# Attention of a three-stage kernel: forty equal slots a row instead of twelve and thirty-two

**Profiler page.** How to read it: one execution, slowest core, us unless ns; L and a number is a source line. 1 busy time by engine, 2 the same in 40 slices (tenths; PEclk the granted TensorE clock), 3 DMA queues, 4 the chain that set the end, 5 groups by cost and what they waited for, 6 DMA issues and landing times.

```text
span 2228.4 us, 40162 instructions
## 1 busy us (share of the span) xinstructions
PE 2059.0 (92%) x13232; PEld 1594.5 (72%) x13232; DVE 1522.2 (68%) x5207; ACT 1264.2 (57%) x2948; POOL 1045.1 (47%) x1150
## 2 busy tenths in 40 slices
PE   6999999869899899898998998998999699999998
PEld 5888888856576576675665665765766478888887
DVE  6888888667647657466376375476474368888887
ACT  4555555545846746646756656557556355555554
POOL 3444444443717617527427347257164244444444
PEclk9999999889999999999999999999999799999999
DMA  6111111001002011011011021020010311111110
GB/s 224 57 58 39 46 41 40 18 20 39 11 1 86 6 48 45 1 53 39 1 58 34 1 67 25 1 74 18 1 67 6 125 24 39 39 39 39 39 39 29
DMA packets 72326, 91.17 MB, mean 41 GB/s; under 512 B 6433, under 2 KB 66233, under 8 KB 71097
## 3 DMA queue, kind: packets, MB, share of 16 engines
q1 hardware_dynamic: 61368, 69.39, 9.3%
q0 software_dynamic: 8448, 18.95, 3.0%
q10 hardware_dynamic: 2304, 0.28, 0.1%
HBM read 40.23 MB, written 48.37 MB: 40 GB/s over the span
## 4 chain that ended last, share of the span: by engine, by line
PE 47%; POOL 18%; DVE 17%; issue 13%; ACT 5%; DMA 0%; POOLq 0%; DVEq 0%; ACTq 0%
PE bank L464 9%; PE bank L466 9%; PE bank L465 9%; POOL prob L1335 7%; POOL hs_d L1322 4%; PE bank L667 3%; PE bank L491 3%; PE bank L601 2%; PE bank L642 2%; PE bank L631 2%; PE bank L656 2%; ACT prob L883 2%; DVE xb L1056 2%; DVE st L968 2%; POOL hl L1302 2%
## 5 line engine op out<-in xcount | busy, mean ns | idle before, releaser
L1056 DVE SCALAR_TENSOR_TENSOR xb<-bank,gate,xb 128x256 f32<-128x256 f32 x1024 | 423.9, 477 | 122.8 <-PE bank L466 122.0
L1335 POOL TENSOR_TENSOR prob<-prob,rden 128x512 f32<-128x512 f32 x320 | 348.3, 1090 | 282.1 <-DVE rden L1186 278.5
L1302 POOL TENSOR_TENSOR hl<-hf,hh 128x512 fp32r<-128x512 f32 x256 | 330.5, 1299 | 232.8 <-ACT hh L758 223.9
L1168 DVE CUSTOM_DVE_ANT_0 prob<-bank,mask 128x256 f32<-128x256 f32 x512 | 197.0, 421 | 263.3 <-PE bank L631 259.3
L757 ACT ACTIVATE hf<-bank,b1s 128x512 f32<-128x512 f32 x256 | 176.5, 689 | 338.1 <-PE bank L466 330.7
L883 ACT ACTIVATE prob<-prob,nmax 128x256 f32<-128x256 f32 x512 | 255.8, 501 | 135.2 <-DVE nmax L1168 134.2
L464 PE MATMUL bank<-w_hi,hh 128*128 128x256 f32 x1024 | 295.9, 289 | 22.6 <-POOL hl L1302 20.4
L1322 POOL DMA_INDIRECT hs_d<-yr,place x128 | 130.5, 1019 | 361.0 <-DVE place L1149 339.9
L465 PE MATMUL bank<-w_hi,hl 128*128 128x256 f32 x1024 | 290.3, 284 | 0.0
L466 PE MATMUL bank<-w_lo,hh 128*128 128x256 f32 x1024 | 290.2, 283 | 0.0
L642 PE MATMUL bank<-ident,prob 128*128 128x128 f32 x1280 | 209.3, 288 | 50.2 <-POOL prob L1335 48.0
(11 more groups left out here) (165 smaller groups left out, 4333.3 us busy)
## 6 DMA issues: line engine op xcount, KB each, us to landing
xb<-in_L_attn_x SPq DMA_DIRECT2D x16, 512.0 KB, 4.0
x_d<-xb SPq DMA_DIRECT2D x16, 512.0 KB, 2.9
x<-x_d SPq DMA_DIRECT2D x8, 1024.0 KB, 5.6
x_d<-x SPq DMA_DIRECT2D x8, 1024.0 KB, 4.4
xb<-x_d SPq DMA_DIRECT2D x16, 512.0 KB, 3.9
out<-xb SPq DMA_DIRECT2D x16, 512.0 KB, 2.9
hrow<-hs_d SPq DMA_DIRECT2D x16, 257.0 KB, 2.7
w_d<-w_hi SPq DMA_DIRECT2D x2, 1024.0 KB
```

The lines of the kernel that those rows point to most:

```text
L1056: dve.scalar_tensor_tensor(out=x, in0=bank[ob][:, (t % 2) * D:(t % 2 + 1) * D], scalar=gate[:, k % 2, t, e:e + 1], in1=x, op0=ALU.mult, op ...
L1168: ins = dve.tensor_tensor_reduce(prob[j % NP][:, h, :], bank[g % NS][:, 0:KEYS], mask[:, which, :], -1.0, 3e38, ALU.add, ALU.min, nmax[:, ...
L1302: pool.tensor_tensor(hl[i % NH][:, :], hf[i % NH][:, :], hh[i % NH][:, :].bitcast(F32), ALU.subtract).then_inc(s_hl)
L1335: pool.tensor_tensor(prob[j % NP][:, :, :], prob[j % NP][:, :, :], rden[:, j % 4, :].unsqueeze(2).broadcast_to([P, 2, KEYS]), ALU.mult).th ...
```

**Starting point.**

| | before |
|---|---|
| time, median of 3 (us) | 2230.57 (2229.94 to 2231.97) |
| the profiled execution's time / span (us) | 2230.17 / 2228.4 |
| PE busy | 2059.0 us, 92% |
| PEld busy (weight loads, overlap PE) | 1594.5 us, 72% |
| DVE busy | 1522.2 us, 68% |
| ACT busy | 1264.2 us, 57% |
| POOL busy | 1045.1 us, 47% |

**Computes.**

```python
# x: 8 rows of 1024 tokens x 256; the stages around attention are layernorm + 8-expert top-2 FFN
x = x + 0.5 * ffn(layernorm(x))
x = x + attn(layernorm(x))
x = x + 0.5 * ffn(layernorm(x))

def attn(x):                       # gamma_h, wq_h, wkv_h, wo_h, ln_g, ln_b, wqkv_l, wo_l, rt_q, rt_kv
    xl = (x - mu) / sqrt(var + 1e-05) * ln_g + ln_b
    q, k, v = split(xl @ wqkv_l, 3)              # 8 heads of 64
    # light: windows of 64 queries look at their own and both neighbour windows
    light_out = softmax(mask(q * scale @ k.T)) @ v  @ wo_l
    # heavy: the 256 tokens of a row with the highest score x @ rt_q (queries), x @ rt_kv (keys)
    sel = argsort(x @ rt)[-256:]
    hq, (hk, hv) = rms(x[sel_q]) @ wq_h, split(rms(x[sel_kv]) @ wkv_h, 2)
    heavy_out = scatter(softmax(hq * scale @ hk.T) @ hv @ wo_h)
    return light_out + heavy_out
```

**Patch.** A row now has 40 slots, one per item, heavy ones last. Every job, statistic, dot, rank piece and scatter of row b is put at a slot counted from the row's first item by a small function; negative numbers lie in the row before. The projections are reordered (K, Q, V of the first half of the tokens, then of the second half), the waits of scores and values are made finer to match, and of row 0 the statistics, the normalisations and half of the dots go into the last FFN groups. Within a slot TensorE's order is as before: first job, turn, second job, scores, third job, values, the rest. Cut to its core:

```diff
-LEAD, B_SLOTS = 4, 32
-A_SLOTS = LEAD + 8
-HADD = 11
-SLOTS = A_SLOTS + B_SLOTS
+LIGHT, SLOTS = 32, 40
...
         def slots():
-            for b in range(ROWS + 1):
-                for a in range(SLOTS if b < ROWS else A_SLOTS + 16):
-                    yield b, a
...
+            return range(-SLOTS, SLOTS * ROWS + 16)
+
+        def is_item(u):
+            return 0 <= u < SLOTS * ROWS
+
+        TAIL = SLOTS * ROWS - 8
+
+        def due(u, slot_of, count):
+            return [(b, i) for b in range(ROWS) for i in range(count) if slot_of(b, i) == u]
+
+        def on(first, *steps):
+            return tuple(itertools.accumulate(steps, initial=first))
+
+        QKV_AT = (on(-20, 2, 1, 2), on(-14, 2, 1, 2), on(-8, 2, 1, 2, 1), on(0, 1, 2, 1), on(6, 1, 1, 2), on(11, 1, 2, 1))
+        QKV_AT = tuple(itertools.chain(*QKV_AT))
+
+        def qkv_slot(b, i):
+            return SLOTS * b + QKV_AT[i]
+        def zt_slot(b, i):
+            return SLOTS * b + (-28, -26, -23, -21)[i]
+        def stat1_slot(b, q):
+            return SLOTS * b - 38 + q // 2
+        def y_slot(b, q):
+            return SLOTS * b - 35 + q // 2
+        def stat2_slot(b, q):
+            return SLOTS * b - 33 + q // 2
+        def z_slot(b, q):
+            return SLOTS * b - 31 + q // 2
+        def dot_slot(b, t):
+            return SLOTS * b - 29 + t
+        def srow_slot(b, i):
+            return SLOTS * b - 21 + i // 2
+        def yr_slot(b, t):
+            return SLOTS * b - 13 + t
+        def rank_slot(b, i):
+            if b == 0:
+                return i - 10 if i < 10 else (i - 10) // 2
+            return SLOTS * b - 19 + i * 26 // 32
+        def place_slot(b, r):
+            return SLOTS * b + ((3, 11) if b == 0 else (-6, 7))[r]
+        def scatter_slot(b, i):
+            r, t = divmod(i, T)
+            return place_slot(b, r) + 1 + t
+        def token_slot(b, i):
+            return SLOTS * b + (20 if b == 0 else 17)
+        def ga_slot(b, r):
+            return SLOTS * b + (21 if b == 0 else 18) + r
+        def hp_slot(b, i):
+            return SLOTS * b + (23 + i if b == 0 else 20 + 2 * i)
+        def hadd_slot(b, kk):
+            return SLOTS * (b + 1) + 8 + 3 * kk
...
             def project(b, i):
-                if i == 0:
-                    pe.wait_ge(s_xll, 4 * b + 4)
-                    if b == 0:
-                        pe.wait_ge(s_wlo, 7)
+                if i in (0, 12, 13):
+                    pe.wait_ge(s_xll, 4 * b + {0: 2, 12: 3, 13: 4}[i])
...
-                    if t == 0 and hp == 0:
-                        pe.wait_ge(*left(("qkv", b, 24)))
-                        pe.wait_ge(*left(("qkv", b, 23)))
+                    if hp == 0 and t in (0, 3, 4):
+                        pe.wait_ge(s_qkv, 25 * b + {0: qkv_with(0, 0), 3: qkv_with(1, 1), 4: qkv_with(0, 1)}[t])
...
+                if hp == 0 and t < T:
+                    pe.wait_ge(s_qkv, 25 * (n // 10) + qkv_with(2, t + 1))
...
             for k in range(GROUPS):
                 ffn_group(k, GROUPS - 1)
-                if k in (12, 13):
-                    for q in range(TG):
-                        attn_stats1(k - 12, q)
-                if k in (14, 15):
-                    for q in range(TG):
-                        attn_stats2(k - 14, q)
-            for i in range(2 * T):
-                dot(0, i // 2, i % 2)
...
+                    if k in (12, 13) and 2 <= s < 6:
+                        attn_stats1(k - 12, s - 2)
+                    if k in (14, 15) and 2 <= s < 6:
+                        attn_stats2(k - 14, s - 2)
+                    if k == 15 and 2 <= s < 10:
+                        dot(0, (s - 2) // 2, s % 2)
...
+                if u == TAIL + 7:
                     ffn_stats(GROUPS)
...
+                if u in (TAIL + 9, TAIL + 10):
+                    ffn_norm(GROUPS, u - TAIL - 9)
...
+            if u in (TAIL + 10, TAIL + 11):
+                jobs += [("T", GROUPS, u - TAIL - 10)]
+            if u == TAIL + 12:
                 jobs += [("lg", GROUPS, 0)]
```

More of the change, by code:

```diff
@@ L1 @@
+import itertools
 from contextlib import ExitStack
@@ L232, in ffn_first @@
             return [("T", k, 0), ("T", k, 1), ("lg", k, 0)]
[L234 to L242, removed]
-        def slots():
-            for b in range(ROWS + 1):
-                for a in range(SLOTS if b < ROWS else A_SLOTS + 16):
-                    yield b, a
@@ L250, in item_back @@
[L250 to L279, removed]
+        def slots():
+            return range(-SLOTS, SLOTS * ROWS + 16)
@@ new lines, in token_slot, with attn_jobs @@
+        def token_slot(b, i):
[6 more added lines that the diff above has]
+            return SLOTS * (b + 1) + 8 + 3 * kk
+        def attn_jobs(u):
+            jobs = [("qkv", b, i) for b, i in due(u, qkv_slot, 25)]
+            jobs += [("srow", b, i) for b, i in due(u, srow_slot, 4)]
+            jobs += [("zt", b, i) for b, i in due(u, zt_slot, 4)]
+            jobs += [("ga", b, r) for b, r in due(u, ga_slot, 2)]
+            jobs += [("hp", b, i) for b, i in due(u, hp_slot, 6)]
+            if u in (TAIL + 10, TAIL + 11):
+                jobs += [("T", GROUPS, u - TAIL - 10)]
+            if u == TAIL + 12:
@@ L280, in attn_jobs @@
                 jobs += [("lg", GROUPS, 0)]
-            j = item_back(b, a, 6)
-            if j is not None and j % HP == HP - 1:
-                jobs += [("op", tile_at(j)[0], 0)]
+            if is_item(u - 6) and (u - 6) % HP == HP - 1:
+                jobs += [("op", tile_at(u - 6)[0], 0)]
             return jobs
@@ L294, in heavy_tile @@
             return n % 10 >= T
-        def row_jobs0():
-            return [("zt", 0, i) for i in range(4)]
         job_no = {}
@@ L305, in build @@
                     job_no[job] = len(job_no)
[L306 to L309, removed]
+        for u_ in slots():
+            for job in attn_jobs(u_):
                 job_no[job] = len(job_no)
@@ L342, in left, with qkv_at, qkv_with @@
             return (s_ho, ST * (x // 10) + x % 10 - T + 1) if heavy_tile(x) else (s_x2, light_before(x + 1))
+        def qkv_at(i):
+            g, k = (0, i) if i < 13 else (1, i - 13)
+            if k < 8:
+                return g, 1 - k // 4, k % 4
+            return g, 2, k - 8 + 5 * g
+        def qkv_with(kind, n):
+            if kind < 2:
+                return (8, 21)[n] if kind == 0 else (4, 17)[n]
+            return 9 + n if n < 5 else 17 + n
         NR = 17
@@ L350, in light_before @@
             return n // 10 * T + min(n % 10, T)
-        def rank_pieces(a):
-            upto = (0, 0, 5, 11, 17, 19, 21, 23, 25, 27, 29, 31, 32)
-            return range(upto[a], upto[a + 1]) if a < A_SLOTS else ()
         def rank_count(b, r, t, half):
@@ L554, in project @@
             def project(b, i):
-                if i == 0:
-                    pe.wait_ge(s_xll, 4 * b + 4)
-                    if b == 0:
-                        pe.wait_ge(s_wlo, 7)
+                if i in (0, 12, 13):
+                    pe.wait_ge(s_xll, 4 * b + {0: 2, 12: 3, 13: 4}[i])
+                if i == 0 and b == 0:
+                    pe.wait_ge(s_wlo, 7)
                 tb = claim(("qkv", b, i))
+                g, kind, n = qkv_at(i)
                 for c in range(C):
-                    if i < 16:
-                        g, kind, ch = i // 8, i // 4 % 2, i % 4
-                        w0, cols = kind * INNER + ch * P, HALO + g * NG
+                    if kind < 2:
+                        w0, cols = kind * INNER + n * P, HALO + g * NG
                         ins = mm3(bank[tb][:, :], [w[:, c, w0:w0 + P] for w in wqkv_s], [w[:, c, cols:cols + NG] for w in xt],
@@ L566, in project @@
                     else:
-                        w0 = (i - 16) * P
+                        w0 = n * P
                         ins = mm3(bank[tb][:, :], [w[:, c, w0:w0 + P] for w in xt], [w[:, c, 2 * INNER:3 * INNER] for w in wqkv_s],
@@ L607, in heavy_project, with scores @@
                 ins.then_inc(s_full)
-            def scores(b, a):
-                j, n, hp = items_of(b, a)
-                t = n % 10
+            def scores(j):
+                n, hp = tile_at(j)
+                b, t = divmod(n, 10)
                 if t < T:
-                    if t == 0 and hp == 0:
-                        pe.wait_ge(*left(("qkv", b, 24)))
-                        pe.wait_ge(*left(("qkv", b, 23)))
-                        if b == 0:
-                            pe.wait_ge(s_halo, 2)
+                    if hp == 0 and t in (0, 3, 4):
+                        pe.wait_ge(s_qkv, 25 * b + {0: qkv_with(0, 0), 3: qkv_with(1, 1), 4: qkv_with(0, 1)}[t])
+                    if j == 0:
+                        pe.wait_ge(s_halo, 2)
                 elif t == T and hp == 0:
-                    for i in (4, 5):
-                        pe.wait_ge(*left(("hp", b - 1, i)))
+                    pe.wait_ge(*left(("hp", b, 3)))
                 for h in range(2):
```

(180 more changed lines are left out.)

**After the run.** Change in run time: -2.2%.

The changed kernel takes 2180.56 us (2178.21 to 2181.91) against 2230.26 us measured beside it: the ratio is 0.9776, 95% interval 0.9764 to 0.9788, a gain of 50 us.

A forecast was written before the change was run, and what follows sets the result against it. TensorE was taken to bound attention (busy 1154.66 of 1234 us). Terms of 45, 8 and 5 us, "together 58 to 62 us", gave 2230.6 - 60.6 = 2170 us, 8 in 10 between 2143 and 2204.

The forecast's parts named there:

- 8 us at the start of attention: Ahead of attention: TensorE's waits for statistics, scales and dots move into the expert groups and partly leave the path, 8 us.
- The wait for probabilities mostly goes: Attention rows: with 25 projections over forty slots, each slot holds more TensorE than VectorE work, so these waits mostly go.
- 6 us a row, 45 us over eight rows: Attention rows: gain from the waits for probabilities that go, out of 10 us of TensorE idle time a row.
- The tail, 5 us forecast: End of attention, 1740 to 1760 us: the weight reload no longer blocks VectorE's statistics while items run, 5 us more.
- the reload starts with all eight items ahead: Tail of the changed kernel: reload before the last eight items, statistics seven slots into them; part of the 5 us.
- The rival: x loaded too late for its statistics, 10 us a row: Every row, slots 37 to 42: VectorE and attention items stand behind late loads, 10 us a row, 2240 us; slower 0.08.
- VectorE has room, 93 us of work against 144: Attention rows: VectorE has 93 us of work a row against TensorE's 144 us.

**Why the prediction was right about the time and wrong about where it comes from.**

The forecast was 2170 us (2143 to 2204), a gain of 60.6 us; 50 us were measured, in the range. Its terms were 45 us from the steady rows, 8 us at the start of attention and 5 us at the tail; they add up to 58 us, which would be 2172.6 us, and the 2.6 us more that the forecast used have no term behind them. Between the two spans, 52 us apart, the traces and the runs give 13 us for the rows and 24 us for the work ahead of attention; the other 15 us lie in the first row of attention and in the tail, 10 of them as idle time in the tail. The misses cancelled, so the total came out by luck.

**The main cause.** About half of the gain, 24 of 50 us, is row 0's preparation (statistics, norms and dots of the first attention row) going into the FFN groups in place of between them. With that alone the kernel before went from 2230.4 to 2206.7 us; with it alone taken out of the changed kernel, that one went from 2180.6 to 2205.2 us. The mechanism is read in the trace: GpSimd and VectorE take their lists in order, so a few small operations between two groups held back hl (the low-order part of the next group's hidden activations, which GpSimd makes and TensorE's matmuls need) three times, up to 7.0 us each, 16.3 us in all, and TensorE restarted at a lowered clock (0.90 granted from 380 to 460 us, against 1.00 after). With the preparation put back, the 16.3 us and the 0.90 came back. The prediction priced the move as 8 us at the gap in front of attention, and this term was under-sized: the stretch from the first attention transpose to the weight reload got only 2.7 us shorter by the move alone, and 20.0 us went ahead of that transpose. The three gaps inside the last FFN groups were left out, though the busy times of the kernel before show them (TensorE 6.33, 5.50 and 3.62 of 10 us from 380, 420 and 450 us).

**The wait for probabilities mostly goes: half right.** Between equal stretches of steady rows it fell from 6.7 to 3.1 us a row. It is the slots that did this: between 520 and 1690 us the wait is 21.0 us with the new slots and the old preparation, and 47.6 us with the old slots and the new preparation. The reason given, that a slot with a projection in it leaves VectorE and GpSimd time, fits this but was not tested by itself.

**"6 us a row, 45 us over eight rows": failed, and it was the largest term.** A wait that goes was taken for time that goes. A row, measured from the copies of its gathered tokens to those of the next, became 158.6 - 156.8 = 1.8 us shorter, some 13 us over seven rows, and TensorE's idle time stayed at 10.5 us a row, because the new table put jobs next to those they wait for. VectorE's dots are products of a token with two routing vectors, and TensorE transposes them into score rows. These transposes are the first job of the slot that follows the last dot, and TensorE is ahead of VectorE: it stood 3.0 us a row there, as the timeline of the changed kernel shows:

```profile
720.41 1.14 POOL L1371 TENSOR_TENSOR prob<-prob,rden 128x512 f32<-128x512 f32 x1 [1.73 <-DVE rden L1225]
...
720.80 1.03 DVE L1150 CUSTOM_DVE_ANT_0 scj<-y_row,rts 128x256 f32<-128x256 f32 x1
...
721.89 0.65 PE L615 MATMUL bank<-ident,scol 128*128 128x128 f32 x4 [3.03 <-DVE scol L1150]
```

With the dots one slot earlier and nothing else changed, a row took 153.7 us and the kernel 2155.5 us. That gave 3.1 of the missing microseconds a row; the waits for the z transposes' copies (1.7 us a row) and V's (0.7 us) are also new, and whether they too would turn into time was not run.

**The tail, 5 us forecast: right in kind, about 10 us of waiting went.** In the old kernel VectorE took the next stage's statistics just after the weight reload had begun. It stood 9.7 us behind the load, the heavy items' maxima stood behind it, and TensorE waited 10.3 us for the probabilities; in the changed kernel VectorE stood 4.5 us and TensorE has no such wait. From the reload to the second FFN stage TensorE idled 18.5 us before and 8.4 us after. With the statistics moved three slots earlier in the changed kernel, they waited 11.3 us, the same stretch grew from 31.6 to 43.6 us and the kernel took 2193.2 us in place of 2180.6. One reading in the prediction was the wrong way round: "the reload starts with all eight items ahead" holds for the kernel before. In the changed kernel four of the last eight items had their scores when it started. How much that and the work that left the tail gave was not taken apart.

**The rival: x loaded too late for its statistics, 10 us a row.** It did not come: VectorE's table of waits from 520 to 1700 us holds only waits for TensorE's scores and output projections, and no load.

**VectorE has room, 93 us of work against 144: right, but the work did not keep its size.** It grew from 96.1 to 103.5 us a row over the steady rows, for the same instructions.

**What to carry to other kernels.**

When engines run static lists in step, leave one whole slot between the slot in which a producer ends and that of its consumer; moving VectorE's dots one slot ahead of the score rows that need them was worth 25 us here (2180.6 to 2155.5 us), as much as any other part. When a table of waits says that a wait goes, ask which wait is next in that slot before counting it as time. And look at the last groups of the stage before: a few small operations in an in-order list between two groups cost 16 us of waiting and a slower clock, 24 us in all.

**What the runs showed of the hardware.**

The same dot (VectorE, two 128x256 float32 operands in SBUF) took 572 ns in the mean before and 859 ns after, over the rows of the same stretch (520 to 1690 us):

```profile
L1111 DVE CUSTOM_DVE_ANT_0 scj<-y_row,rts 128x256 f32<-128x256 f32 x112 | 64.0, 572 | 0.0
```

```profile
L1150 DVE CUSTOM_DVE_ANT_0 scj<-y_row,rts 128x256 f32<-128x256 f32 x112 | 96.2, 859 | 8.1
```

Its median stayed near 0.42 us; the number of long ones (over 0.6 us) went from 21 to 45 of 112. Every long one, in both traces, overlaps a GpSimd operation with two inputs in SBUF. Those of 1.03 us started within a normalisation (720.41 and 720.80 us above) and ended 0.28 us behind it, and those of 2.1 to 2.7 us ran through two such operations:

```profile
712.99 1.28 POOL L1348 TENSOR_TENSOR xt_lo<-xf_t,xt_hi 128x512 fp32r<-128x512 f32 x1
...
713.39 2.16 DVE L1150 CUSTOM_DVE_ANT_0 scj<-y_row,rts 128x256 f32<-128x256 f32 x1
...
714.22 1.04 POOL L1371 TENSOR_TENSOR prob<-prob,rden 128x512 f32<-128x512 f32 x1
```

The maxima, which read a PSUM bank, kept 421 and 420 ns, beside GpSimd or not. The ranks that read srow and a mask in SBUF went from 657 to 828 ns in the mean, since 72 of 116 and no longer 49 of 122 fell on a normalisation and took 1.12 us. The new table thus puts such operations beside GpSimd's more often. These two groups make 96.2 - 64.0 + 96.0 - 80.2 = 48.0 us of VectorE's added 56.7; that it is the pairing, and not something else in the new table, is read from the overlaps, and no run here changed it alone. The Trainium skill, page "SBUF — State Buffer", section "SBUF: two separate sides", says that a VectorE operation with two SBUF inputs and a GpSimd operation that reads SBUF use one shared pair of ports as an exclusive lock: whichever starts first has it for its whole instruction, and the other waits. The trace agrees in the main: the dots that started second ended 0.28 us behind the normalisation, and the reader of PSUM did not grow. Six dots of 1.6 to 1.8 us in the changed kernel don't show the order by their starts: they started 0.3 to 0.4 us ahead of the normalisation, beside a scatter of GpSimd, and still ended 0.29 us behind it.
